# SyncE waits for the whole first tile of x before it issues the other loads, the L0 weights first among them

**Profile.** One profiled execution on the slowest core, in us unless ns is written; L12 is line 12 of the kernel. 1 busy time (PEld: TensorE's weight loads), 2 busy tenths in 40 slices (PEclk: granted clock), 3 DMA queues, 4 the chain that ended last, 5 costly groups with the idle time before them and its releaser, 6 DMA issues.

```text
span 176.2 us, 3616 instructions; the slowest of 8 cores (171.1 to 176.2 us)
## 1 busy us (share of the span) xinstructions
PE 166.6 (95%) x1250; PEld 116.7 (66%) x1250; DVE 139.4 (79%) x424; ACT 122.1 (69%) x219; POOL 100.7 (57%) x107
## 2 busy tenths in 40 slices
PE   7999996999989999999999999997999999999993
PEld 7988985985544545544545545543664689999993
DVE  0637579949998977997769769999899999995632
ACT  2053949478959998587777767539977979679540
POOL 1203538528994597958588597254574925427500
PEclk9999997599999999999999999999999999999999
DMA  4989820000021312114441714030211000010003
GB/s 87 219 97 321 240 77 0 0 4 2 10 49 29 61 37 60 35 29 98 50 89 30 91 32 89 0 61 4 60 30 32 4 0 2 4 60 0 36 27 119
DMA packets 20593, 10.01 MB, mean 57 GB/s; under 512 B 17888, under 2 KB 18400, under 8 KB 20576
## 3 DMA queue, kind: packets, MB, share of 16 engines
q1 hardware_dynamic: 20576, 9.78, 25.6%
HBM read 4.54 MB, written 1.05 MB: 32 GB/s over the span
## 4 chain that ended last, share of the span: by engine, by line
PE 49%; DVE 20%; ACT 11%; SPq 7%; DMA 6%; issue 5%; POOL 1%; DVEq 0%
DMA x<-x_in 6%; DVE rgate L461 3%; PE ps_R L844 3%; PE ps_R L846 3%; PE ps_R L845 3%; ACT rows L618 3%; PE ps_Z L844 3%; PE ps_Z L846 2%; PE ps_Z L845 2%; DVE state L480 2%; PE ps_Z L766 2%; PE ps_T L766 2%; SPq L212 2%; SPq L215 2%; DVE agg_lo L455 2%
## 5 line engine op out<-in xcount | busy, mean ns | idle before, releaser
L269 POOL TENSOR_TENSOR norm_rstd<-norm_var,minus_half 128x4 f32<-128x4 f32 (+1 forms) x18 | 17.9, 993 | 36.9 <-DVE norm_var L357 22.9
L300 POOL TENSOR_TENSOR kept<-zgate,state 128x512 f32<-128x512 f32 x20 | 26.0, 1298 | 11.1 <-ACT zgate L681 11.1
L295 POOL TENSOR_TENSOR state_lo<-state,state_hi 128x512 f16<-128x512 f32 x20 | 23.3, 1167 | 11.6 <-ACT state_hi L666 9.8
L618 ACT ACTIVATE rows<-x,norm_shift,norm_rstd 128x128 f32<-128x128 f32 x48 | 19.8, 482 | 10.3 <-POOL norm_shift L272 10.2
L345 DVE BATCH_NORM_STATS2 norm_stats<-x 128x6 f32<-128x128 f32 x64 | 14.1, 280 | 9.4 <-DMA x<-x_in 9.1
L675 ACT ACTIVATE rgate<-ps_R,brz,gscale 128x512 f32<-128x512 f32 x20 | 15.5, 773 | 5.1 <-PE ps_R L846 4.8
L461 DVE SCALAR_TENSOR_TENSOR rgate<-ps_H,bhn,rgate 128x512 f32<-128x512 f32 x20 | 14.9, 744 | 4.3 <-ACT rgate L675 3.3
L681 ACT ACTIVATE zgate<-ps_Z,brz,gscale 128x512 f32<-128x512 f32 x20 | 15.4, 772 | 2.6 <-PE ps_Z L846 2.5
L670 ACT ACTIVATE agg_hi<-ps_Q 128x512 f16<-128x512 f32 x20 | 11.9, 593 | 6.2 <-PE ps_Q L865 6.1
L455 DVE TENSOR_TENSOR agg_lo<-ps_Q,agg_hi 128x512 f16<-128x512 f32 x20 | 13.7, 685 | 1.1 <-ACT agg_hi L670 0.9
L864 PE MATMUL ps_Q<-pattern,node_hi 128*128 128x128 f16 x80 | 11.1, 219 | 0.4 <-issue 0.2
(11 more groups left out here) (299 smaller groups left out, 493.1 us busy)
## 6 DMA issues: line engine op xcount, KB each, us to landing
x<-x_in SPq DMA_DIRECT2D x4, 256.0 KB, 9.8
adjT<-adjT_in SPq DMA_DIRECT2D x4, 256.0 KB, 10.1
adj<-adj_in SPq DMA_DIRECT2D x4, 256.0 KB, 10.5
out<-hid SPq DMA_DIRECT2D x3, 256.0 KB, 2.5
fold_pack<-fold_in SPq DMA_DIRECT2D x1, 512.0 KB, 6.4
late_pack<-late_in SPq DMA_DIRECT2D x1, 448.0 KB, 10.1
node_hi<-state_hi SPq DMA_TRANSPOSE x16, 2.4
node_lo<-state_lo SPq DMA_TRANSPOSE x16, 2.5
```

The costliest lines, as they stand in the source:

```text
L269: nc.gpsimd.tensor_tensor(at(n.rstd, part), at(n.var, part), at(minus_half, part), ALU.pow)\
L295: nc.gpsimd.tensor_tensor(state_lo[g][:], state[g][:], state_hi[g][:], ALU.subtract).then_inc(state_ready, 1)
L300: nc.gpsimd.tensor_tensor(kept[g][:], zgate[g][:], state[g][:], ALU.mult).then_inc(kept_done, 1)
L618: last = nc.scalar.activation(of(rows, b), of(x, b), ACT.Relu, bias=n.shift[:, b:b + 1], scale=n.rstd[:, b:b + 1])
```

**Old kernel.**

| what | before |
|---|---|
| time, median of 3 runs | 175.05 us (174.3 to 175.36) |
| profiled execution, span of the slowest core | 176.2 us |
| spans of the 8 cores | 171.1 to 176.2 us |
| TensorE busy | 166.6 us, 95% |
| VectorE busy | 139.4 us, 79% |
| ScalarE busy | 122.1 us, 69% |
| GpSimd busy | 100.7 us, 57% |
| read from HBM / written | 4.54 MB / 1.05 MB |
| load of one x tile, median from issue to landing | 9.8 us |
| load of fold_pack, from issue to landing | 6.4 us |
| share of `DMA x<-x_in` in the chain that ended last | 6% |

**Task.**

```python
h = jnp.maximum(_layernorm(x, axis=-1), 0.0)
x = x + _L0_gnn_ref(h, adj, L0_gnn_weight, L0_gnn_bias)   # relu([h, (adj/rowsum) @ h] @ W + bias)
h = jnp.maximum(_layernorm(x, axis=-1), 0.0)
x = x + _L1_gnn_ref(h, adj, nodemask, weight, w_ih, w_hh, b_ih, b_hh)   # 5 rounds of message + GRU
...
x = x + _L2_gnn_ref(...)
...
x = x + _L3_gnn_ref(...)
return x
```

**Patch.** SyncE issues the first x, waits until it has landed whole, and only then issues everything else; among these the L0 weights now stand ahead of `fold_in`, `hhT_in` and the columns. No other engine's list changes.

```diff
-            load_x(0); load_fold(); load_hh(); load_columns(); load_l0(); load_adjT(0); load_x(1); load_adj(0); ...
+            load_x(0)
+            sp.wait_ge(x_loaded[0], 16)
+            load_l0(); load_fold(); load_hh(); load_columns(); load_adjT(0); load_x(1); load_adj(0); load_adjT(1); ...
```

More of the change, by code:

```diff
@@ L243, in turn_low @@
                 sp.dma_start_transpose(graphs(node_lo[g][:]), state_lo[g][:]).then_inc(lo_turned[g], 16)
-            load_x(0); load_fold(); load_hh(); load_columns(); load_l0(); load_adjT(0); load_x(1); load_adj(0); load_adjT(1); load_x(2); load_adj(1); load_adjT(2); load_adj(2); load_x(3); load_adjT(3); load_adj(3); load_late()
+            load_x(0)
+            sp.wait_ge(x_loaded[0], 16)
+            load_l0(); load_fold(); load_hh(); load_columns(); load_adjT(0); load_x(1); load_adj(0); load_adjT(1); load_x(2); load_adj(1); load_adjT(2); load_adj(2); load_x(3); load_adjT(3); load_adj(3); load_late()
             turn_high(2); turn_low(2); turn_high(4); turn_low(4); turn_high(5); turn_low(5); turn_high(7); turn_low(7)
```

**Predicted.** The prediction took the supply of data as the bound, with VectorE waiting for the first and fourth x. Later loads added 1.7 us to 175.05 us, giving 176.8 us, range 173.5 to 179.8.

**After the run.** New time over old: 1.0085, so slower.

| what | before | with the change |
|---|---|---|
| time, median of 5 runs | 175.05 us (174.3 to 175.41) | 176.57 us (176.05 to 176.98) |
| ratio | 1 | 1.0085, interval 1.0057 to 1.0113 |
| profiled execution, span of the slowest core | 176.2 us (core 0) | 174.8 us (core 1) |
| spans of the other seven cores | 171.1 to 173.2 us | 170.9 to 174.4 us |

The change makes the kernel 0.85% slower, 1.5 us. The two spans read the other way round: each is one execution only, and the profiled one of before has on core 0 a fall of the clock near 29 us. Its 176.2 us is more than its timed runs bear out. In the five executions of the changed kernel for which all spans are known, the time is 1.75 to 1.84 us above the span of the slowest core, so that 175.05 us belongs to a slowest core of about 173.3 us (an estimate by that difference).

The account below looks back on a forecast made before the run.

Parts of the forecast that it names:

- The chance most favoured, slower by over 1%: For the whole kernel's time, the prediction gave slower by over 1% a chance of 0.51, within 1% 0.32.
- The first x lands 1.5 us sooner, but off the path: First load: x lands near 4.5 us in place of 6, hidden since constant matmuls fill TensorE until past 10 us.
- The extremes of fold come about 1 us late, but are swallowed by the delay of the rest: Extremes of fold: about 1 us behind where TensorE wants them, at no added cost beside the later loads' delay.
- The missing 0.35 to 0.4 MB cost 1.7 us at the fourth x, and the rest follows: Load queue: bytes not moved by 5.7 us, at about 220 GB/s, put the fourth x near 24.8 us, 1.7 us added.
- If no core's clock falls, the other side wins: Core 0's clock, 0.53 at 30 to 36 us: without such falls, about 173.8 us; chance of over 1% faster 0.17.

**Why the prediction was right in its time and wrong in its mechanism.**

The forecast of 176.8 us stands beside 176.57 us measured, and this closeness is luck: the sum charged 1.7 us to a wait that no core had after the change, and the measured 1.5 us has another source. The chance most favoured, slower by over 1%, did not come about either; the loss is 0.85%.

**The main cause.** The wait for the first x makes the kernel slower because the loads behind it come later, TensorE stands idle for them near 10 to 14 us on some cores, and its clock then falls to half on those; the time is that of the slowest core. In five executions of the changed kernel 16 of 40 core spans had lost clock. They averaged 173.9 us against 171.5 us for the others, and the slowest core was one of them in all five. In the one execution that was profiled, the falls began near 14 to 15.5 us, each behind such a wait (1.02, 1.27 and 0.74 us); for the other four executions only the mean clock is on record, so that their falls lay at the same place is an inference. On the slowest core of the profiled execution the sums of `adjT`'s rows still started at 13.67 us, beside 13.61 us on the same core before; the delay of 2.7 us arose wholly behind that, at half clock. That idle time alone brings such falls was shown without touching a load: with 17 matmuls on a constant tile taken out of a stretch where TensorE waits anyway, 24 of 32 spans lost clock, against 0 of 80 in the kernel before on that chip, and the ratio was 1.0126 (1.0038 to 1.0214). In its profiled execution four of the five falls began near 15 to 16 us, about 2 us behind the end of the stretch that was left idle; the fifth, on the slowest core, came near 31 us and is another one.

**How large it is.** In the changed kernel the slowest core at full clock spans 172.4 us on average over the five executions, and the slowest of all 174.7 us. So the lost clock is worth 2.3 us of the time, and without it the change would stand near 174.2 us (172.4 plus the 1.8 us between span and time), an estimate that puts it below the 175.05 us of before. The estimate is a rough one, since the slowest at full clock is picked from about five cores of an execution and not from eight, which makes it come out too low. By it the measured loss of 1.5 us is 2.3 us for the clock, less 0.8 us for all else; the early first x brought the row of extremes 0.5 us forward, and where the rest comes from is not shown.

**"The first x lands 1.5 us sooner, but off the path."** Right for most of the gain, wrong for the rest. Its statistics began 2.6 us sooner on average (4.05 in place of 6.63 us), and before, it was on the path: the row of extremes stood 5.24 or 5.25 us behind that point on every core, and TensorE waited 0.16 to 1.40 us for x's normed rows on seven of the eight. With the change that wait is gone, but only 0.5 us reached the row of extremes, because TensorE's matmuls on the constant tile end at 10.1 to 11.5 us in either kernel. An engine that is busy with such matmuls until just before the data come is no proof of slack, but it does bound what earlier data can give.

**"The extremes of fold come about 1 us late, but are swallowed by the delay of the rest."** The lateness was right: fold landed at 9.4 us on average in place of 8.2, and VectorE waited up to 4.6 us for it. It was not swallowed by any later delay: on two cores it left TensorE waiting 1.02 and 1.27 us, and both lost clock. On the other six TensorE waited 0.15 us or less for the extremes. With the loads in their old order behind the wait, fold landed at 8.2 us again and TensorE waited for it on no core.

**"The missing 0.35 to 0.4 MB cost 1.7 us at the fourth x, and the rest follows."** This is the step that failed, although its figure gave the time. The delay was there for the near loads: `adjT` of the first group landed 1.4 us later on average (12.4 in place of 11.0), the second x 1.6 us later (13.8 in place of 12.2). By the fourth x it had melted to 0.3 us (19.9 in place of 19.6; 0.8 us if core 0, with its 23.0 us before, is left out), and the latest fourth x of any core even came sooner, at 20.3 us in place of 23.0. VectorE waited for it on no core. The wait of 2.83 us that the prediction built on was core 0's; the only other core with such a wait before was core 3, with 1.26 us, and on the other six VectorE never stood still for the fourth x, which had landed 0.6 to 3.6 us before VectorE came to it. So a delay of under 1 us mostly went into slack. One core was taken for eight. If the loads had held up every core, those at full clock would have grown by some 1.7 us; they spanned 171.5 us, where cores 1 to 7 of the profiled execution before averaged 172.1 us. The deficit itself came about (on average over the cores the loads had moved 0.35 MB less by 8 us, and 0.03 MB less by 22 us); how the queue made it up was not tried. Such a wait does exist and is dear where it occurs, but it comes with other kernels too: with the sums of `adjT`'s rows put behind the L0 products, one core waited 3.35 us for the second and 1.76 us for the fourth x and took 175.5 us at full clock, the longest of its eight; with only the 17 matmuls taken out of the kernel before, one waited 2.00 us for the fourth x and took 174.5 us, with a fall of its clock near 31 us.

**"If no core's clock falls, the other side wins."** The prediction saw the clock, but only as something that the change might take away. It was the other way round: the change brings such falls to 16 of 40 spans, and a core that lost clock was rare before (2 of 184 spans and 0 of 80 in the runs of before on two chips). The Trainium skill's page "TensorE: Matmul & The Clock Gate", section "What's actually happening", knows two levels of that clock, 1.2 and 2.4 GHz; the trace agrees, with 0.50 or 1.00 in every stretch that holds no change of level. The same page's section "HAM oscillation — how this bites in real kernels" describes a kernel in which waits for DMA between groups of matmuls bring the clock down, so that the next group starts slow. Here too the clock fell behind waits for loads, and on the slowest core it stayed at 0.50 through the L0 products that followed. But that section's waits are of about 3 to 5 us, and those of the changed kernel were of 0.74 to 1.27 us; the measurement decides.

**Which half of the change.** The wait. Alone it gave a ratio of 1.0052 (1.0012 to 1.0093) and 13 of 64 spans with lost clock; the new order alone gave 1.0018 (0.9979 to 1.0057) and 1 of 72. Whether the order adds to the wait is not settled: 1.0052 and 1.0085 were not measured side by side and their intervals overlap. A share of the order is likely but not shown: in the profiled executions TensorE waited over 1 us for the extremes of fold on two cores with the whole change and on none with the wait alone.

**What to carry to other kernels.**

Look at every core before a wait of the profiled one is put into a sum. Here the costliest wait of the slowest core existed on two of eight. Where the time is that of the slowest of eight cores, a load that comes 1 us late can cost more through the matmul clock than through itself, and the count of cores with a mean clock of 0.99 or less shows that sooner than any mean span. Matmuls on a constant tile are free only where TensorE would have waited; 32 of them, 2.1 us by their pace, put into a stretch that was already on the path made the full-clock cores 1.4 us longer than before on the same chip, and the kernel as a whole slower (ratio 1.0151).

**What the runs showed of the hardware.**

- The clock fell behind small waits. It fell on the cores where TensorE stood idle for 1.25, 1.73 and 0.88 us in all between 9 and 15 us (the changed kernel) and 0.84 us (the wait alone), and on none of the twelve others of these two runs, which were idle for 0.39 us or less.
- The amount is not all. In the kernel before, run again, four cores waited 1.73 to 2.02 us for the normed rows, with the first transposes behind that, and kept 1.00; with the idle time placed behind the row of extremes instead, just ahead of the spread and of the sums of the rows, a wait of 1.09 us was followed by a fall on four of eight cores. Those four were idle for 1.35 to 2.27 us in all between 9 and 15 us, the others for 1.09 to 1.55 us. With the L0 products put right behind the spread of the peak, in the changed kernel, one core waited 1.31 us for the extremes and kept 1.00. What about the place matters was not isolated.
- A fall costs about 3.4 or 1.7 us of work (an estimate, half of the 6.83 or 3.41 us for which the profiled executions show 0.50), and the span takes a good part of it: the cores of the changed kernel that lost clock spanned 2.4 us more on average.
- The first x alone on the queue was there at 3.84 to 5.03 us; with fold issued 0.46 us behind it, at 6.09 to 7.66 us.
